# Preparing the feed-forward stage's ternary weights and first quantised rows inside the attention stage before it

**Profile.** One profiled execution on the slowest core, in us unless ns is written; L12 is line 12 of the kernel. 1 busy time (PEld: TensorE's weight loads), 2 busy tenths in 40 slices (PEclk: granted clock), 3 DMA queues, 4 the chain that ended last, 5 costly groups with the idle time before them and its releaser, 6 DMA issues. The chain is left out here.

```text
span 3240.8 us, 41910 instructions
## 1 busy us (share of the span) xinstructions
PE 2931.7 (90%) x16101; PEld 1588.1 (49%) x16101; DVE 1640.8 (51%) x3314; ACT 1275.4 (39%) x1809; POOL 1284.7 (40%) x1025
## 2 busy tenths in 40 slices
PE   7999899999999999697988999978887899988798
PEld 3565344444334444243467889843333333322587
DVE  4625645644554565585651122256652877785400
ACT  4433444344344334364521111124433466565232
POOL 2332466665675566701243222214555220000433
PEclk9999999999999999898998999989998899999899
DMA  1500000000000000000024555520001000000476
GB/s 55 139 4 29 11 5 10 6 5 6 11 6 6 11 1 1 27 1 29 1 101 175 189 213 199 198 79 6 7 7 34 10 14 8 10 11 1 140 231 175
DMA packets 76857, 175.74 MB, mean 54 GB/s; under 512 B 19549, under 2 KB 54290, under 8 KB 63860
## 3 DMA queue, kind: packets, MB, share of 16 engines
q0 software_dynamic: 21744, 118.63, 10.6%
q1 hardware_dynamic: 54916, 54.43, 5.6%
HBM read 141.70 MB, written 27.64 MB: 52 GB/s over the span
## 5 line engine op out<-in xcount | busy, mean ns | idle before, releaser
L1559 POOL TENSOR_TENSOR l1x_added<-l1x_added,l1x_probs 128x1024 f32<-128x1024 f32 x224 | 527.1, 2353 | 264.7 <-ACT l1x_probs L1830 199.0
L1927 DVE TENSOR_REDUCE l1x_tops<-l1x_ring 128x1 f32<-128x512 f32 x512 | 326.7, 685 | 191.9 <-PE l1x_ring L1639 191.6
L1158 DVE TENSOR_REDUCE l3a_halves<-l3a_ring 128x1 f32<-128x512 f32 x512 | 324.0, 683 | 88.3 <-PE l3a_ring L1000 84.7
L1830 ACT ACTIVATE l1x_probs<-l1x_slots 128x1024 f32<-128x1024 f32 x256 | 261.7, 1023 | 238.6 <-PE l1x_slots L1683 236.7
L1676 PE MATMUL l1x_slots<-l1x_Q,l1x_K 64*128 64x512 f32 x1152 | 309.3, 614 | 6.7 <-ACT l1x_probs L1828 5.5
L1117 ACT ACTIVATE l3a_probs<-l3a_slots 128x1024 f32<-128x1024 f32 x256 | 248.1, 1021 | 166.1 <-PE l3a_slots L1021 166.1
L1698 PE MATMUL l1x_pv<-l1x_probs,l1x_V 128*64 128x512 f32 x1152 | 281.8, 605 | 0.0
L3566 DVE TENSOR_TENSOR l2f_hh<-l2f_sg,l2f_hid 128x256 f32<-128x256 f32 (+1 forms) x184 | 69.8, 380 | 212.9 <-ACT l2f_sg L3413 197.3
L3413 ACT ACTIVATE l2f_sg<-l2f_hid 128x256 f32<-128x256 f32 (+1 forms) x184 | 64.5, 351 | 286.5 <-PE l2f_hid L3329 276.6
L952 POOL TENSOR_TENSOR l3a_OT<-l3a_raw,l3a_rsum 128x512 f32<-128x512 f32 x16 | 20.2, 1265 | 394.3 <-DVE l3a_rsum L1189 394.3
L3329 PE MATMUL l2f_hid<-l2f_xgT,l2f_gate 128*128 128x256 f32 (+1 forms) x736 | 165.8, 348 | 2.3 <-ACT l2f_xgT L3400 1.5
(11 more groups left out here) (709 smaller groups left out, 5210.6 us busy)
## 6 DMA issues: line engine op xcount, KB each, us to landing
l1x_w<-in_l_qkv SPq DMA_DIRECT2D x16, 384.0 KB, 3.0
slots_in<-zeros SPq DMA_DIRECT2D x1, 4992.0 KB, 18.3
l2f_yg<-rows_out SPq DMA_DIRECT2D x8, 512.0 KB, 5.6
l2f_xg<-slots_in SPq DMA_DIRECT2D x15, 272.0 KB
slots_in<-zeros SPq DMA_DIRECT2D x1, 2944.0 KB, 19.3
x<-in_x SPq DMA_DIRECT2D x4, 512.0 KB, 9.1
l1f_w<-in_l_w SPq DMA_DIRECT2D x2, 1024.0 KB, 7.2
x<-x SPq DMA_DIRECT2D x4, 512.0 KB, 2.9
```

The lines of the kernel that those rows point to most:

```text
L1158: nc.vector.tensor_reduce(halves[:, k % 2, col:col + 1], bank_of(banks[e]), AX.X, ALU.max).then_inc(s["bank_done"], 1)
L1559: ins = nc.gpsimd.tensor_tensor(added[h][:], added[h][:], probs[:, n % PROBS, :, :], ALU.add)
L1830: ins = nc.scalar.activation(p, s2[m % 2], ACT.Exp)
L1927: ins = nc.vector.tensor_reduce(tops[:, e * NT + t, h:h + 1], bank, AX.X, ALU.max)
```

**Starting point.**

| | us |
|---|---|
| median of three runs | 3235.5 (3228.64 to 3237.46) |
| span of the profiled execution | 3240.8 |
| TensorE busy in the span | 2931.7 (90%) |
| VectorE / ScalarE / GpSimd busy | 1640.8 / 1275.4 / 1284.7 |
| l1x: row sums' additions on GpSimd (L1559, 224) | 527.1, 2.353 each |
| l1x: row maxima on VectorE (L1927, 512) | 326.7, 0.685 each |
| l1x: exponentials on ScalarE (L1830, 256) | 261.7, 1.023 each |

**Computes.**

```python
x = x + tanh(g_xattn[1]) * L1_xattn(ctx, layernorm(x), mask, ...)   # 16 heads of 64, keys: 1024 rows and 77 latents
x = x + tanh(g_ffn[1]) * L1_ffn(layernorm(x), w1, conv_w, conv_b, w2)

def act_quant(x):
    scale = 127.0 / clip(max(abs(x), axis=-1, keepdims=True), 1e-05)
    return clip(round(x * scale), -128, 127) / scale
def weight_quant(w):
    scale = 1.0 / clip(mean(abs(w)), 1e-05)
    return clip(round(w * scale), -1, 1) / scale
def bit_linear(x, w):                      # forward value
    return einsum('bsd,hd->bsh', act_quant(x), weight_quant(w))
def L1_ffn(x, w1, conv_w, conv_b, w2):     # hidden 1024, three taps over the tokens
    ...
    return bit_linear(h, w2)               # h = silu(conv(bit_linear(x, w1)))
```

**Modification.**

`take_ahead` allocates tiles that live over both stages. `plan64` gets events in phases 4 to 12, each behind the fourth of five groups of a half: sums of the weights' sizes, their total by a matmul, rounding and bf16 copies by halves, and for chunks 0 and 1 the norm's statistics, quantising, transposing and the row of step sizes. The raw weights are loaded into `xn`, one after the other. In `ffn1` the plan starts with the taps and then the first widening; chunks 2 and 3 stay where they were.

```diff
+    prepare = {} if not ahead else {
+        (4, 0): [("wsum", 0)], (4, 1): [("total", 0)], (5, 0): [("tern", 0, 0)], (5, 1): [("tern", 0, 1)],
+        (7, 0): [("wsum", 1)], (7, 1): [("total", 1)], (8, 0): [("tern", 1, 0)], (8, 1): [("tern", 1, 1)],
+        (10, 0): [("xstats", 0)], (10, 1): [("xquant", 0), ("xstats", 1)], (11, 0): [("xturn", 0), ("xquant", 1)],
+        (11, 1): [("xstep", 0)], (12, 0): [("xturn", 1)], (12, 1): [("xstep", 1)]}
...
+                if g == 3:
+                    for kind, *of in prepare.get((at, h), ()):
+                        if kind in ("total", "xturn", "xstep"):
+                            job(kind, *of)
+                        else:
+                            events.append((kind, None, *of))
... (SyncE, attention)
+                if ahead is not None and at == 3:
+                    sp.dma_start(ahead.conv[:], ahead.conv_in).then_inc(s["conv_loaded"], 16)
+                    sp.wait_ge(s["proj_done"], projected["xt", NC - 1])
+                    sp.dma_start(raw_w.rearrange("p (k m) -> p k m", k=KD), ahead.w_in[0].rearrange("(k p) m -> p k m", p=P)).then_inc(s["raw_loaded"], 16)
+                if ahead is not None and at == 8:
+                    sp.wait_ge(s["ahead_kept"], 2)
+                    sp.dma_start(raw_w.rearrange("p (k m) -> p k m", m=D), ahead.w_in[1].rearrange("(k p) m -> p k m", p=P)).then_inc(s["raw_loaded"], 16)
... (GpSimd, attention)
+            def size_ahead(n):
+                pool.wait_ge(s["xvar_ready"], n + 1)
+                step.add(pool.tensor_scalar(ahead.size[:, n, :], ahead.mv[:, n, :, 1], EPS, None, ALU.add))
+                step.wait()
+                step.add(pool.tensor_tensor(ahead.size[:, n, :], ahead.size[:, n, :], power[:, 0:CT], ALU.pow))
+                step.wait()
+                lean_out(ahead.lean[:, n, :], ahead.mv[:, n, :, 0], ahead.size[:, n, :]).then_inc(s["xsize_ready"], 1)
... (TensorE, attention)
+            def total_ahead(m, i):
+                out = slot_free(pe, m)
+                pe.wait_ge(s["part_ready"], i + 1)
+                nc.tensor.matmul(out[:, 0:1], c.ones[:], ahead.part[:, i:i + 1], start=True, stop=True).then_inc(s["ahead_psum"], 1)
+            def turn_ahead(m, n):
+                out = slot_free(pe, m)
+                pe.wait_ge(s["xquant_ready"], CT * (n + 1))
+                for k in range(KD):
+                    for t in range(CT):
+                        last = nc.tensor.transpose(out[:, k * CH + t * P:k * CH + (t + 1) * P], xn[:, n, t, k * P:(k + 1) * P], c.ident[:])
+                last.then_inc(s["ahead_psum"], 1)
+            def steps_ahead(m, n):
+                out = slot_free(pe, m)
+                for t in range(CT):
+                    g = n * CT + t
+                    last = nc.tensor.transpose(out[:, t * P:(t + 1) * P], ahead.step_size[:, g:g + 1].broadcast_to([P, P]), c.ident[:])
+                last.then_inc(s["ahead_psum"], 1)
... (ScalarE, attention)
+            def weights_ahead(i, half):
+                act.wait_ge(s["ahead_round"], 2 * i + half + 1)
+                nc.scalar.activation(ahead.columns(ahead.wt[i], i, half), ahead.columns(raw_w, i, half), ACT.Identity,
+                                     bias=ahead.shift[:, 0:1]).then_inc(s["ahead_kept"], 1)
+            def normalise_ahead(n):
+                act.wait_ge(s["ahead_kept"], 4)
+                act.wait_ge(s["xsize_ready"], n + 1)
+                for t in range(CT):
+                    ins = nc.scalar.activation(xn[:, n, t, :], x[:, n * CT + t, :], ACT.Identity, scale=ahead.size[:, n, t:t + 1], bias=ahead.lean[:, n, t:t + 1])
+                ins.then_inc(s["xnorm_ready"], 1)
... (VectorE, attention)
+            def sum_ahead(i):
+                dve.wait_ge(s["raw_loaded"], 16 * (i + 1))
+                dve.wait_ge(s["conv_loaded"], 16)
+                nc.vector.tensor_reduce(ahead.part[:, i:i + 1], raw_w, AX.X, ALU.add, apply_absolute_value=True).then_inc(s["part_ready"], 1)
+            def ternary_ahead(i, half):
+                at = ahead.columns(raw_w, i, half)
+                ahead_step.wait()
+                ahead_step.add(nc.vector.tensor_scalar(at, at, ahead.unit[:, i:i + 1], ROUND, ALU.mult, ALU.add))
+                ahead_step.wait()
+                nc.vector.tensor_scalar(at, at, ROUND - 1.0, ROUND + 1.0, ALU.max, ALU.min).then_inc(s["ahead_round"], 1)
+            def stats_ahead(n):
+                dve.wait_ge(out_ready[n], 1)
+                if n:
+                    dve.wait_ge(s["xvar_ready"], n)
+                for t in range(CT):
+                    step.add(nc.vector.bn_stats(stats[:, t, :], x[:, n * CT + t, :]))
+                step.wait()
+                for t in range(CT):
+                    ins = nc.vector.bn_aggr(ahead.mv[:, n, t, :], stats[:, t, :])
+                ins.then_inc(s["xvar_ready"], 1)
... (quantise_ahead, keep_ahead, rows_ahead, mean_ahead: the code of quantise, keep_x, keep_steps, mean_weight of ffn1, on slots)
... (plan1)
-    plan = [("stats", 0), ("stats", 1), ("sum", 0), ("total", 0), ("quant", 0), ("mean", 0), ("turn", 0), ("step", 0), ("quant", 1),
-            ("weights", 0, 0), ("turn", 1), ("step", 1), ("weights", 0, 1)]
-    side = {0: [("stats", 2)], 1: [("sum", 1)], 2: [("quant", 2), ("total", 1)], 3: [("mean", 1), ("turn", 2), ("step", 2), ("stats", 3)],
-            5: [("quant", 3)], 6: [("turn", 3), ("step", 3)], 7: [("weights", 1, 0)]}
+    plan = [("taps", None)]
+    side = {0: [("stats", 2)], 2: [("quant", 2)], 3: [("turn", 2), ("step", 2), ("stats", 3)], 5: [("quant", 3)], 6: [("turn", 3), ("step", 3)]}
```

More of the change, by code:

```diff
@@ L1212, in _, with plan64 @@
                     add_out(bank_of(e[1]), e[3], outs, *e[4:])
-def plan64(pairs, rms):
+def plan64(pairs, rms, ahead=False):
     phases = B * pairs
@@ L1358, in plan64, with cross64 @@
     return events
-def cross64(nc, c, name, w_qkv, w_o, gate, ctx_in, mask, mask_t, ln, rms=None, out_ln=None, out_b=None, x_copy=None):
+def cross64(nc, c, name, w_qkv, w_o, gate, ctx_in, mask, mask_t, ln, rms=None, out_ln=None, out_b=None, x_copy=None, ahead=None):
     PAIRS = w_qkv.shape[0]
@@ L1370, in cross64 @@
     CW = 96
-    plan = plan64(PAIRS, rms is not None)
+    plan = plan64(PAIRS, rms is not None, ahead is not None)
+    shown = {(e[0], e[2]): n + 1 for n, e in enumerate([e for e in plan if e[0] in ("total", "xturn", "xstep")])}
     jobs = [e for e in plan if e[0] in ("cx", "xt", "q", "k", "c", "qs", "ks", "cs", "v")]
@@ L1427, in cross64 @@
             rest.append((gam, rms))
-        n_rest, rows_total = 16 * len(rest), 8 if rms is not None else 7
+        n_rest, rows_total = 16 * len(rest), 7 + (rms is not None) + (ahead is not None)
         names = ("c_loaded ln_loaded rest_loaded mask_loaded rows_set mrow_ready gates_ready w_loaded0 w_loaded1 cx_ready "
@@ L1433, in cross64 @@
                  "wo_psum acc_ready close_step ovar_ready olean_ready acc_normed bias_added scaled dve_step")
+        if ahead is not None:
+            names += (" raw_loaded conv_loaded part_ready ahead_psum ahead_step ahead_round ahead_kept xvar_ready xsize_ready xnorm_ready "
+                      "xquant_step xquant_ready xq_kept xrow_kept")
+            raw_w = xn[:].rearrange("p i t d -> p (i t d)")
         s = {n: c.semaphore(f"{name}_{n}") for n in names.split()}
@@ L1483, in _ @@
                 pool.memset(sq[2][:], 0.0).then_inc(s["rows_set"], 1)
+            if ahead is not None:
+                pool.memset(ahead.shift[:], -ROUND).then_inc(s["rows_set"], 1)
             step = Tally(pool, s["pool_step"])
@@ L1720, in _ @@
                     score(*e[1:])
+                elif e[0] == "total":
+                    total_ahead(*e[1:])
+                elif e[0] == "xturn":
+                    turn_ahead(*e[1:])
+                elif e[0] == "xstep":
+                    steps_ahead(*e[1:])
                 elif e[0] == "value":
@@ L1831, in exponentials, with keep_ahead, rows_ahead @@
                 ins.then_inc(slot_done[m % 2], 1)
+            def weights_ahead(i, half):
[8 more added lines that the diff above has]
+                ins.then_inc(s["xnorm_ready"], 1)
+            def keep_ahead(m, n):
+                act.wait_ge(s["ahead_psum"], shown["xturn", n])
+                for k in range(KD):
+                    ins = nc.scalar.activation(ahead.xq[:, k, n * CH:(n + 1) * CH], s2[m % 2][:, k * CH:(k + 1) * CH], ACT.Identity, bias=ahead.shift[:, 0:1])
+                ins.then_inc(slot_done[m % 2], 1)
+            def rows_ahead(m, n):
+                act.wait_ge(s["ahead_psum"], shown["xstep", n])
+                nc.scalar.activation(ahead.row[:, n * CH:(n + 1) * CH], s2[m % 2][:, 0:CH], ACT.Copy, scale=ahead.mean[:, 0:1]).then_inc(slot_done[m % 2], 1)
             for e in plan:
@@ L1835, in _ @@
                     exponentials(*e[1:])
+                elif e[0] == "tern":
+                    weights_ahead(*e[2:])
+                elif e[0] == "xstats":
```

(111 more changed lines are left out.)

76 lines of the change are left out of this document (20 added, 56 removed).

**Effect.** New time over old: 1.0088, so slower.

The changed kernel takes 3266.1 us (median of four runs, 3261.0 to 3267.5) beside 3236.5 us for the kernel before (now of four runs). The ratio is 1.0088, with a 95% interval of 1.0073 to 1.0103: slower by 24 to 33 us. The profiled execution took 3267.5 us, with a span of 3265.7 us.

What follows compares the result with a forecast made beforehand. The prediction took TensorE to bound the attention and a chain of short steps the feed-forward stage's start. It summed 3235.5 - 9 + 22 = 3248.5 us, said 3246 because some waits would meet slack, and gave a range of 3230 to 3260.

Steps and rivals of the forecast that it cites:

- What bounds each stage: Attention: bound by TensorE, busy 79.09 of 80 us; feed-forward stage: a chain of short steps, TensorE doing little at its start.
- The gain: Feed-forward stage: 9 us saved, 7 from an earlier first SiLU and perhaps 2 from the second weight.
- a first SiLU that stays behind the taps: Feed-forward start: first SiLU still waits behind chunk 2's normalisation and GpSimd's 24 taps; near 1372.3 against 1379.5, 7 us.
- the second weight: Later in the feed-forward stage: its preparation, moved away, gives back perhaps 2 us more.
- TensorE's own work: Attention: sixteen transposes, eight step turns and two totals cost TensorE about 4 us.
- the size of the cost, 22 us: Attention: new work in every engine's queue between two scores; terms 4, 9, 6 and 3 us.
- the two chunks' statistics: Attention: VectorE, GpSimd and ScalarE loop between scores, 4.5 us for each chunk, 9 together.
- the batch's closing: Attention, closing of batch 0: same engine loop; its two stretches hold 74.48 and 75.52 us of TensorE work instead of 79.09.
- the quantising of chunk 1: Attention: one 3 us quantising ahead of reductions TensorE waits for; with two VectorE sums of 2.29 us, put at 6.
- The weights: Attention: two VectorE sums of 2.29 us ahead of reductions, totals in TensorE's own work, four ternary halves at 3 us.
- The discount: Whole kernel: some waits overlap with slack, so 3246 us is forecast instead of the sum 3248.5.

**Why the prediction was right in its direction and too small in its size.**

The main cause of the 29.6 us by which the kernel got slower is waiting inside the attention. The changed kernel lets VectorE, GpSimd and ScalarE wait for one another between two scores; TensorE, which in the kernel before is busy 59.2 of 60 us there, then waits for them. Its idle time in the attention grew from 47.6 to 70.6 us. One run kept every added instruction and changed only its place: ScalarE's normalisations and weight copies half a phase behind the factors and rounded weights that they read, sums, rounding and quantising where VectorE has no maxima behind them. With that the idle time was 48.2 us, the attention took 1053.5 us instead of 1081.3, and the kernel 3238.3 us, 0.9997 (0.9987 to 1.0008) of the kernel before. So 28 of the 38 us that the attention had grown by were order. The rest is 10.2 us, or 7.2 against a second profile of the kernel before, whose attention took 3 us more ahead of any place where work was added. TensorE's own added instructions (3.4 us) and its new waits for a PSUM slot (3.7 us) account for these 7 us.

The prediction was 3246 us, with a range of 3230 to 3260; the measured 3266.1 lies outside it. Point by point:

- **What bounds each stage.** The prediction said that the attention is bound by TensorE and the feed-forward stage's start by a chain of short steps. The trace after agrees: the 23 us of added waits in the attention are TensorE's own idle time, and the start of the feed-forward stage leaves it idle for 11.63 us.
- **The gain.** It said 9 us: 7 from a first SiLU that stays behind the taps, and 2 from the second weight. The stage became 7.0 us shorter, and the first SiLU came 7.9 us sooner after the stage's start. The mechanism was shown by a change of GpSimd's order alone: with six taps ahead and eighteen behind the norm of chunk 2, the first SiLU moved from 19.7 to 9.8 us after the start and the stage from 134.1 to 123.7 us. The 2 us of the second weight did not show apart. The next attention was 1.5 to 1.9 us shorter in every profile of a changed kernel, which the prediction did not have and no run explains.
- **TensorE's own work.** It said 4 us. The eight transposes of a chunk took 1.09 us and the four turns of its step sizes 0.60, so 3.4 us for both chunks. With only the rows' events placed otherwise, phases 11 and 12, which hold them, grew by 4.1 us in all, waits for the PSUM slot included.
- **The step that failed: the size of the cost, 22 us.** Counted as the growth of TensorE's delay behind the attention's first phase, it measured 35 us (from 1.7 to 36.8). The term that failed most is the one for the two chunks' statistics, 4.5 us each. It took as the price what the batch's closing, with the same loop of VectorE, GpSimd and ScalarE, costs TensorE (4.6 and 3.6 us of its busy time in the two stretches that it was read from). For chunk 0 the price was nearly right: the same instruction of TensorE comes 18.7 us later than in the kernel before ahead of the place and 23.5 us behind it (counted from the program's start), so 4.9 us. For chunk 1 the delay grows from 23.5 to 33.4 us, 9.9 us. There the quantising of chunk 0 stands in front of the statistics on VectorE, so that the loop started about 3 us later, and the 7.73 us of idle time were followed by matmuls at 1.2 GHz (granted clock 0.66 in that stretch), which the sum had no term for. The loop is the mechanism that the prediction named; that it would start late, behind another added instruction of the same engine, is what it lacked.
- **The second miss, of the same kind:** the quantising of chunk 1 was put at 3 us. It stands ahead of maxima in a first half of a phase; TensorE waited 3.34 us and again ran at the lower clock, and the place cost 5.7 us (a delay of 34.7 us grew to 40.4). One of its small steps took 2.24 us instead of 0.17. The sentence that has this term is also added up wrongly: two sums of 2.29 us and 3 us are 7.6 us, and it says 6.
- **The weights.** Sums, totals and rounding were put at about 8 us in the terms; the same way of reading gives 9.5 us (8.7 to 18.2 us of delay). With them alone in it the attention was 8.6 us longer than before, and the kernel took 3247.1 us beside 3239.9.
- **The discount.** It took 2.5 us off because some waits would meet slack; the cost came out above the sum of its terms instead. Slack there was, but the order did not use it: ScalarE is free for 4.0 or 4.7 us ahead of 28 of the 32 ninth exponentials, and normalised a chunk there with no added delay of TensorE once its factors had been made half a phase before.

The Trainium skill, in "PSUM — Partial Sum Buffer", section "Engine vs sequencer instructions", says that the queues of ScalarE, VectorE and GpSimd are strictly first in, first out. The trace agrees: in the changed kernel ScalarE idled for 10.83 us ahead of a normalisation, and the exponential behind it started at 1071.25 us, though its scores had been written by 1062.44 us.

**What to carry to other kernels.**

Work moved beside a saturated engine is cheap only if each engine finds its inputs ready when its turn comes, and it is not free even then. Put the producer on one engine and the consumer on another at least one gap apart, and each into a gap of its own engine: here the same instructions made the attention 38 us longer in one order and 10 us in another. And before moving work out of a stage's start, follow what its first steady instruction stands behind in its own engine's order. Here the first widening came 16.9 us sooner, but the first SiLU only 7.9, because 24 small GpSimd instructions stood ahead of it; moving 18 of them behind one short chain gave 10 us more. With both, the other order and the moved 18 instructions, the kernel took 3226.3 us, 0.9966 (0.9950 to 0.9982) of the kernel before. What those 18 would give in the kernel before, without the move, was not run.

**What the runs showed of the hardware.**

**A tiny VectorE instruction held for a whole GpSimd instruction.** In the changed kernel's timeline:

```profile
1111.55 0.17 DVE L2141 RECIPROCAL ahead_scale<-ahead_top 128x4 f32<-128x4 f32 x1
1111.63 2.34 POOL L1594 TENSOR_TENSOR l1x_added<-l1x_added,l1x_probs 128x1024 f32<-128x1024 f32 x1 [3.61 <-ACT l1x_probs L1889]
1111.76 2.24 DVE L2143 TENSOR_SCALAR ahead_scale<-ahead_scale 128x4 f32<-128x4 f32 x1
1114.04 1.14 DVE L2146 TENSOR_SCALAR l1x_xn<-l1x_xn,ahead_scale 128x256 f32<-128x256 f32 x4
...
1115.83 0.61 PE L1674 MATMUL l1x_ring<-l1x_Kb,l1x_Qb 64*128 64x512 bf16 x2 [3.34 <-DVE l1x_tops L2018]
```

The multiplication of 128x4 numbers takes 0.17 us in the other chunk, and for both chunks in the kernel with the rows placed otherwise; here it began 0.13 us after a GpSimd addition and ended at 1114.00 us, 0.03 us after the addition's end at 1113.97. It stood on the way to the maxima that TensorE waited for.

The kernel before shows the same on a cast of 128x16 numbers that VectorE makes 17 times in the attention. Where no GpSimd instruction runs beside it, twice, it takes 0.18 and 0.20 us. The other 15 all last until 0.04 to 0.07 us after the end of the GpSimd instruction that was running: 2.21 us where that one had begun 0.21 us before, 1.89 us where it had begun 0.53 us before.

The Trainium skill, in "SBUF — State Buffer", section "SBUF: two separate sides", describes an exclusive lock on a port pair that VectorE and GpSimd share, held for a whole instruction by whoever starts first. It holds for a VectorE instruction in a mode that uses two ports, or with two inputs in SBUF against a GpSimd instruction that reads SBUF. The ends that fall together agree with that; which mode these instructions ran in, no row shows.

**The clock after a wait.** TensorE's idle times of 7.73 and 3.34 us in the changed kernel were both followed by score matmuls of nearly twice the usual length (2.08 and 1.91 us for four, against 1.02 to 1.13). The granted clock was 0.66 from 1072 to 1080 us and 0.75 from 1110 to 1120 us. An idle time of 2.94 us, at the statistics of chunk 0, was followed by four in 1.98 us as well. Behind each, the delay against the kernel before grew by another 1.9 to 2.4 us, on top of the idle time's own length. The Trainium skill, in "TensorE: Matmul & The Clock Gate", section "What's actually happening", has two levels, with the lower as the one that activity lifts. The trace agrees: the granted clock was 1.00 again from 1080 to 1090 us, after TensorE had been busy for 7.51 us of the 8 before.

**Two lengths of the program's first stage.** With the same instructions, the first attention took 143.4 to 143.6 us in five profiles and 149.5 to 150.5 us in three. In the long ones the matmuls between 18 and 24 us still take nearly twice as long (four of 128x154 took 1.40 us instead of 0.79). The difference belongs to the execution and not to the kernel: the changed kernel took 150.5 us there, and 143.5 with only its later taps split. It accounts for 6 to 7 us between single profiles; what sets it, no run shows.
